# Expert rows gathered block by block, the second expert product in float32, and the scan's B and C rows broadcast from DRAM

## The chip, the cores and the metric

One NeuronCore of one Trainium2 chip runs the whole program. The metric is the device time of one execution in microseconds (us). Engines are named as in the profile: PE (TensorE), DVE (VectorE), ACT (ScalarE), POOL (GpSimd) and SP (SyncE, which here only issues transfers); PEld is PE's weight load. SPq, ACTq and POOLq are the instruction queues of those engines when they issue transfers.

## The reference, cut to what matters

The input is 4096 tokens (16 sequences of 256) of 128 channels. Layer 0 adds a selective scan and a mixture of 8 experts; layer 1 adds a small per-token attention over 16 heads and a second mixture of experts. Both mixtures choose 2 experts per token.

```python
x_bc = einsum('bld,dn->bln', x, W_bc)          # 16 B values, 16 C values per token
B_sel, C_sel = x_bc[..., :16], x_bc[..., 16:]
delta = softplus((x @ W_dt) @ W_dtproj + b_dtproj)
A_bar = exp(delta[..., None] * -exp(A_log))     # one decay per channel and state n
Bx = (delta * x)[..., None] * B_sel[:, :, None, :]
all_h = scan over tokens: h = A_bar * h + Bx
y = sum over n of C_sel[..., n] * all_h[..., n];  y + D_param * x
# experts (each layer): softmax gate, the two best of 8, renormalised
h = gelu(x @ w1[expert] + b1[expert]);  out = h @ w2[expert] + b2[expert]
out = sum over the two chosen of weight * out
# layer 1 attention, per token: softmax(K) over heads with V, softmax(Q) with the result
```

## The kernel before

Tokens lie in 32 tiles of 128, in 8 groups (`GROUPS`) of 4 tiles, 512 tokens. Each engine's program is written out by hand; the engines meet in semaphores (`s_...`), and each executes its own list strictly in order.

**Start of layer 0.** Group by group DVE normalises (L887), PE transposes (L649), ACT copies out (L459), PE multiplies by `wdt` (L673), by `wbc` (L676), by the gate (L656) and by `wdp` (L684), and ACT and DVE make the softplus. `scan_input` on DVE (L995 to L1003) splits the 32 rows of B and C into three bfloat16 parts. ACT and POOL split `w1` and `w2` into float16 high and low halves, and the tokens' rows into high and low (`rows_high`, `rows_low`). SP fills the DRAM table `slots` with empty rows (L324).

**Route and dispatch.** `route(l)` on DVE finds for each of the 8192 (token, choice) pairs a slot, so that the slots of one expert fill whole blocks of 128, 72 blocks in all. POOL then scatters rows to their slots in DRAM: 64 indirect transfers per layer, one tile and one choice each (L425). Only when all have landed does SP load `b2` and the rows of the blocks (L329 to L335).

**Scan.** For each group and each of 16 states n, DVE runs `drive(n+1)` (L1073, one 128x512 product), `scan(n)` (L1082, two instructions) and `weigh(n-1)` (L1091, one product). The rows B_n and C_n that `drive` and `weigh` read lie in PSUM, where PE spreads them to all partitions (`spread`, L690). PE sums the weighed states (`y_sum`, L709). ACT makes the decays of the next group (`decay_of`, L521).

**Blocks.** In groups 2 to 7 one block enters at each of the first 12 steps of a group: PE turns its rows (`block_turn`, L717), ACT copies (`block_in`, L525), PE does the first product in three float16 terms (`block_up`, L732 to L734), ACT applies gelu (L533) and casts to float16 (L539), DVE makes the low half (`block_split`, L1045), PE does the second product from the float16 halves (`block_down`, L744 to L749), DVE adds the two halves of the result (`block_out`, L1050), and POOL scatters it to the table `results` (L431). A row buffer is loaded again only when the block six before it has been scattered (L335). Layer 1 is built alike, with the head work of a group in place of the scan: DVE products (L1208, L1231), PE sums (`head_sum`, L827), groups 0 and 1 without blocks.

**Ends of the layers.** `combine` reads both results of each token (SP, L356) and adds them with their weights on DVE (L970).

Of the kernel before, what the change touches and what calls it, by code (L numbers as in the profile page):

```python
# [37 lines left out]
FIRST = 2  # L38
BPG = BLOCKS // (GROUPS - FIRST)
ROWF = 2 * D + 2  # L40
DRAIN = 5
BACK = 4
HR = 3
DISP = 4
XIN = 4
XR = 6
assert BLOCKS >= 2 * TILES + NE - 1 and BPG % XR == 0 and BPG + DRAIN - 1 <= NS


class Steps:  # L50


    def __init__(self, eng, sem):
        self.eng, self.sem, self.n, self.off = eng, sem, 0, 0
# [5 lines left out]
    def wait(self):  # L60

        self.eng.wait_ge(self.sem, self.off + self.n)
# [4 lines left out]

    @contextmanager
    def loop(self, first, end, per):

        n0 = self.n
        with self.eng.Fori(first, end) as i:
            self.off = (i - first) * per
            yield i
        assert self.n == n0 + per, (self.n - n0, per)
        self.n, self.off = n0 + per * (end - first), 0


def hold_of(eng, held):


    return lambda: None


def build(nc, a, out):
    ctx = ExitStack()
    with ctx:
# [9 lines left out]
        def dram(name, shape, dt):  # L97
# [11 lines left out]
        parts = sb("parts", [P, NTOK], BF16)  # L109
        rows = sb("rows", [P, TILES, ROWF], F16)  # L110
        decay = sb("decay", [P, NS, GC])
        work = sb("work", [P, 8, GC])
        w1h = sb("w1h", [P, 2 * NE * HID], F16)
        w1l = sb("w1l", [P, 2 * NE * HID], F16)
        w2 = sb("w2", [P, 2 * NE, HC, 2, D], F16)
        xrow = sb("xrow", [P, XR, ROWF], F16)
        xrT = sb("xrT", [P, 2, 2 * D], F16)
        hid = sb("hid", [P, 2, HID])
        hid_h = sb("hid_h", [P, HR, HID], F16)
        hid_l = sb("hid_l", [P, 2, HID], F16)  # L120
        res = sb("res", [P, XR, D])
        b1 = sb("b1", [P, 2 * NE * HC])
        idf = sb("idf", [P, P])
        idh = sb("idh", [P, P], F16)
        table = sb("table", [1, 1])
        ones_h = sb("ones_h", [1, P], F16)
        upper = sb("upper", [P, P], BF16)
        ones = sb("ones", [P, P], BF16)
        pick = sb("pick", [96, 2 * NS], BF16)
        wbc = sb("wbc", [P, 96])  # L130
# [13 lines left out]
        count_i = sb("count_i", [P, BLOCKS], I32)  # L144
        count = sb("count", [P, BLOCKS])
        topw = sb("topw", [P, 2, TILES])
        slot = sb("slot", [P, 2, TILES], I32)
# [4 lines left out]
        py = ps("py", [P, GC])  # L152
        px = ps("px", [P, 2 * D], F16)
        ph = ps("ph", [P, HID])
        po = ps("po", [P, GC])

# [4 lines left out]
        s_b2p = sem("s_b2p")  # L161
        s_b2 = sem("s_b2")
        s_stage = [sem(f"s_stage{i}") for i in range(8)]
        s_zeroed = [sem(f"s_zeroed{l}") for l in range(2)]

        s_disp = [[sem(f"s_disp{l}_{i}") for i in range(DISP)] for l in range(2)]
        s_row = [sem(f"s_row{i}") for i in range(XR)]
        s_sent = [sem(f"s_sent{i}") for i in range(XR)]
# [6 lines left out]
        s_held = [sem(f"s_held{i}") for i in range(3)]  # L175
# [8 lines left out]
        s_bc, s_parts = sem("s_bc"), sem("s_parts")  # L184
# [5 lines left out]
        s_rhi = sem("s_rhi")  # L190
        s_rlo = sem("s_rlo")
# [4 lines left out]
        s_bb, s_cb = sem("s_bb"), sem("s_cb")  # L196
# [8 lines left out]
        s_l1, s_gelu, s_hl = sem("s_l1"), sem("s_gelu"), sem("s_hl")  # L205
        s_hh = sem("s_hh")
# [14 lines left out]
        stage = decay_all.rearrange("p (s c) -> p s c", s=8)  # L221
        rows_id = rows[:, :, :].rearrange("p t c -> p (t c)").bitcast(I32).rearrange(
            "p (t c) -> p t c", t=TILES)[:, :, D]
        w2_all = w2[:, :, :, :, :].rearrange("p n c k d -> p (n c k d)")

        rows_all = rows[:, :, :].rearrange("p t c -> p (t c)")
        b2 = rows_all.bitcast(F32)[0:1, 0:NE * D]
        b2_parts = rows_all[0:1, 2 * NE * D:4 * NE * D]

        parts_f = parts[:, :].bitcast(F32)  # L230
        wqkv = parts_f[:, 0:3 * D]
        gb = parts_f[:, 3 * D:5 * D].rearrange("p (k d) -> p k d", k=2)
        fill = xrow[:, 0, :]
        tmp_a = hid_h[:, 0:2, :].rearrange("p r c -> p (r c)").bitcast(F32)
        tmp_b = hid_l[:, :, :].rearrange("p r c -> p (r c)").bitcast(F32)
        yT = work[:, 7, :]
        xTg = work[:, 6, :]
        fill_id = fill[:, :].bitcast(I32)[:, D:D + 1]
# [7 lines left out]
        SMALL = 13  # L246

        def ids_of(r):
            return xrow[:, r, :].bitcast(I32)[:, D:D + 1]
# [10 lines left out]
        def blockno(l, g, j):  # L260

            return (g - FIRST) * BPG + (j + l * BLOCKS)

        def turn(l, g, j):

            return (g - FIRST) * (BPG // XR) + (j // XR + l * (BLOCKS // XR))

        def turned(par):

            return ph[:, :] if par else py[:, :]  # L270

        def xfT(par):

            return tmp_b[:, :] if par else tmp_a[:, :]

        def logs(g):

            return tmp_b[:, :] if g % 2 else tmp_a[:, :]
# [5 lines left out]
        def block_of(i, lag, wrap):  # L284


            j = i - lag
            return j if (j >= 0 or wrap) and j < BPG else None

        def hidden(l, j):  # L290

            return py if l == 1 and j % 2 else ph

        def expert(e, g, j):
            return e.value_load(eid[0:1, col((g - FIRST) * BPG + j)], min_val=0, max_val=NE - 1)


        @block.sync
        def _(e):
# [5 lines left out]
            small = [(wbc[:, 32 * q:32 * q + 32], a["W_bc"]) for q in range(3)]  # L305
# [9 lines left out]
            for i in range(2 * NE):  # L315
                l, n = i // NE, i % NE
                if i >= 8:
                    e.wait_ge(s_wlo, i - 7)
                e.dma_start(stage[:, i % 8, 0:HID], a[f"w1_{l}"][n]).then_inc(s_stage[i % 8], 16)
                e.dma_start(stage[:, i % 8, HID:2 * HID], a[f"w2_{l}"][n]).then_inc(s_stage[i % 8], 16)  # L320

            e.wait_ge(s_const, 1)
            for l in range(2):
                e.dma_start(slots_dram[l].rearrange("(b p) c -> p b c", p=P),  # L324
                            fill[:, :].unsqueeze(1).to_broadcast([P, BLOCKS, ROWF])).then_inc(s_zeroed[l], 16)

            for l in range(2):
                for i in range(DISP):
                    e.wait_ge(s_disp[l][i], 16 * 2 * TILES // DISP)  # L329
                e.dma_start(b2, a[f"b2_{l}"]).then_inc(s_b2, 16)  # L330

                def block_rows(g, j, used):
                    if used:
                        e.wait_ge(s_sent[j % XR], turn(l, g, j) * 16)
                    e.dma_start(xrow[:, j % XR, :], slots_dram[l][bass.ds(blockno(0, g, j) * P, P), :])\  # L335
                        .then_inc(s_row[j % XR], 16)

                for j in range(BPG):
                    block_rows(FIRST, j, l * BPG + j >= XR)
                for g in range(FIRST + 1, GROUPS):  # L340
                    for j in range(BPG):
                        block_rows(g, j, True)
                for r in range(XR):
                    e.wait_ge(s_sent[r], 16 * (l + 1) * (BLOCKS // XR))
# [952 lines left out]
```

## Time and profile before

| | us |
|---|---|
| three runs | 1058.42, 1059.3, 1061.85 (median 1059.3) |
| the profiled execution | 1057.84 |
| its span, first to last instruction | 1056.1 |
| busy in the span: DVE | 839.7 (80%) |
| PE | 689.7 (65%) |
| ACT | 528.1 (50%) |
| POOL | 387.0 (37%) |
| bytes moved by DMA | 58.47 MB, 55 GB/s on average |

The profile is of one execution. Its busy shares are averages over stages with different limits, so they say which engine works most, not which one sets the end of a stage. A group's "mean ns" is the duration of one instruction; successive instructions of an engine overlap by some tens of ns, so a loop's pitch (the distance of equal instructions) is read from starts.

### The profile page before, as it was taken

Reading aid. Unit: us, or ns where it says so; the run is one execution under the profiler, and the core shown is the slowest. Engines: PE = TensorE matmul, PEld = TensorE weight load, DVE = VectorE, ACT = ScalarE, POOL = GpSimd, SP = SyncE. Lnnn points to the kernel's source line nnn. Section 1 sums busy time; section 2 is a strip of 40 time slices with the busy share of each in tenths; the row PEclk is TensorE's granted clock in tenths of the full one; section 3 lists DMA queues with packets and bytes.
Section 4 is the critical chain, followed back from the end, with each engine's and each line's share of the span. In section 5 each row is a group of like instructions: output and inputs, shape, how many; then the busy total and the mean of one; then the engine's idle time right before and its main releaser. Section 6 shows DMA issues by size and latency. Waiting matters only on the chain.

```text
span 1056.1 us, 17046 instructions
## 1 busy us (share of the span) xinstructions
PE 689.7 (65%) x4452; PEld 432.5 (41%) x4452; DVE 839.7 (80%) x1702; ACT 528.1 (50%) x1217; POOL 387.0 (37%) x358
## 2 busy tenths in 40 slices
PE   1883366499898989898812534133687787869670
PEld 0331122154555555554501533122565565647450
DVE  4898999699999999999966764804776859495968
ACT  2567533257676767677504511003565666565630
POOL 1565477613131313131302537872232232333320
PEclk9856598789898989899965556666797977889785
DMA  8359911111010101010050001111111111111108
GB/s 245 97 124 157 162 52 48 49 28 40 19 43 18 38 22 39 20 39 22 25 155 17 1 0 46 43 50 38 29 32 29 35 34 29 33 32 38 35 15 239
DMA packets 80124, 58.47 MB, mean 55 GB/s; under 512 B 9922, under 2 KB 71816, under 8 KB 80036
## 3 DMA queue, kind: packets, MB, share of 16 engines
q1 hardware_dynamic: 67108, 38.42, 17.1%
q0 software_dynamic: 8704, 16.87, 5.1%
q10 hardware_dynamic: 4224, 2.10, 0.7%
q8 instruction: 45, 0.74, 0.3%
q14 instruction: 43, 0.35, 0.1%
HBM read 28.89 MB, written 29.50 MB: 55 GB/s over the span
## 4 chain that ended last, share of the span: by engine, by line
DVE 34%; PE 21%; POOL 13%; ACT 12%; issue 11%; DMA 8%; SPq 1%; ACTq 0%; DVEq 0%; POOLq 0%
POOL slots L425 13%; ACT decay L521 5%; DVE decay L1231 4%; PE pb L827 4%; DVE work L1082 4%; DMA results<-res,xrow 3%; DVE hid_l L1045 3%; DVE x L970 3%; DVE work L1224 3%; DMA xrow<-slots 2%; PE py L709 2%; DVE work L1091 2%; PE po L749 2%; DVE res L1050 2%; PE ph L732 2%
## 5 line engine op out<-in xcount | busy, mean ns | idle before, releaser
L431 POOL DMA_INDIRECT results<-res,xrow x144 | 163.8, 1138 | 465.6 <-DVE res L1050 451.9
L425 POOL DMA_INDIRECT slots<-rows,slot x128 | 137.6, 1075 | 72.2 <-issue 36.0
L1082 DVE TENSOR_TENSOR_SCAN work<-decay,work 128x256 f32<-128x256 f32 x256 | 162.7, 679 | 1.1
L533 ACT ACTIVATE hid<-ph,b 128x128 f32<-128x128 f32 x432 | 123.2, 368 | 70.8 <-PE ph L734 61.4
L709 PE MATMUL py<-work,idf 128*128 128x512 f32 x256 | 140.0, 636 | 1.1 <-DVE work L1091 1.0
L525 ACT COPY xrT<-px 128x256 f16<-128x256 f16 x144 | 53.3, 370 | 146.1 <-PE px L717 145.9
L749 PE MATMUL po<-w,hid_h 128*128 x576 | 122.7, 293 | 0.0
L690 PE MATMUL pb<-parts,pick 96*128 96x512 bf16 x256 | 86.0, 418 | 45.1 <-DVE work L1091 22.9
L748 PE MATMUL po<-w,hid_l 128*128 x576 | 114.3, 234 | 0.0
L1045 DVE TENSOR_TENSOR hid_l<-hid,hid_h 128x512 f16<-128x512 f32 x144 | 98.7, 686 | 17.8 <-ACT hid_h L539 17.6
L1050 DVE TENSOR_REDUCE res<-po 128x128 f32<-128x256 f32 x144 | 59.4, 412 | 64.8 <-PE po L749 64.7
L521 ACT ACTIVATE decay<-big,avec 128x512 f32<-128x512 f32 x128 | 82.5, 712 | 51.3 <-DVE work L1082 51.2
L732 PE MATMUL ph<-xrT,w1h 128*128 128x128 f16 x432 | 94.7, 240 | 14.4 <-issue 9.2
L733 PE MATMUL ph<-xrT,w1h 128*128 128x128 f16 x432 | 94.2, 238 | 0.0
L734 PE MATMUL ph<-xrT,w1l 128*128 128x128 f16 x432 | 94.0, 238 | 0.0
L539 ACT CAST hid_h<-hid 128x512 f16<-128x512 f32 x144 | 89.0, 618 | 4.5
L827 PE MATMUL pb<-decay,idf 128*128 128x256 f32 x256 | 68.6, 421 | 33.0 <-DVE decay L1208 33.0
L1091 DVE TENSOR_TENSOR work<-work,pb 128x512 f32<-128x512 f32 x128 | 86.6, 678 | 3.4 <-PE py L709 3.4
L1073 DVE TENSOR_TENSOR work<-work,pb 128x512 f32<-128x512 f32 x128 | 87.4, 683 | 1.1
L744 PE MATMUL po<-rows,ones_h 1*128 x144 | 42.0, 292 | 56.7 <-DVE res L1050 52.8
L717 PE MATMUL px<-idh,xrow 128*128 128x128 f16 x288 | 43.1, 234 | 52.7 <-DVE rows L1059 31.4
L690 PEld LDWEIGHTS pb<-parts,pick 96*128 96x128 bf16 x256 | 23.9, 103 | 126.2 <-DVE work L1091 51.3
(189 smaller groups left out, 1430.5 us busy)
## 6 DMA issues: line engine op xcount, KB each, us to landing
slots<-xrow SPq DMA_DIRECT2D x2, 4644.0 KB, 50.0
xrow<-slots SPq DMA_DIRECT2D x144, 64.5 KB
decay<-in_w SPq DMA_DIRECT2D x32, 256.0 KB, 3.7
decay<-results SPq DMA_DIRECT2D x16, 256.0 KB, 3.7
big<-results SPq DMA_DIRECT2D x16, 256.0 KB, 4.8
results<-res,xrow POOLq DMA_INDIRECT x144, 2.3
x<-in_x SPq DMA_DIRECT2D x4, 512.0 KB, 6.2
slots<-rows,slot POOLq DMA_INDIRECT x128, 2.4
```

Of the source, the lines that this page charges most:

```text
L425: e.indirect_dma_start(slots_dram[l], bass.IndirectOffsetOnAxis(slot[:, k, t:t + 1], 0), rows[:, t, :], None).then_inc(s_disp[l][i], 16)
L431: e.indirect_dma_start(res_dram[l], bass.IndirectOffsetOnAxis(ids_of(j % XR), 0), res[:, j % XR, :], None, bounds_check=NRES - 1, oob_is_e ...
L521: e.activation(decay[:, n, :], big[:, group(g)], ACT.Exp, scale=avec[:, n:n + 1]).then_inc(s_a, 1)
L533: ins = e.activation(hid[:, j % 2, c * P:(c + 1) * P], hidden(l, j)[:, c * P:(c + 1) * P], ACT.Gelu, bias=b1[:, col(en * HC + (l * NE * HC ...
L690: e.matmul(pb[:, bank, :], pick[:, c + n:c + n + 1].to_broadcast([96, P]), parts[0:96, group(g)], start=True, stop=True).then_inc(ready, 1)
L709: e.matmul(py[:, :], idf[:, :], work[:, 4 + n % 2, :], start=(n == 0), stop=(n == NS - 1))\
L732: e.matmul(o, w1h[:, at], xh, start=True, stop=False)
L748: e.matmul(high, hl, w2_all[:, bass.ds(at, D)], start=False, stop=False)
L749: ins = e.matmul(both, hh, w2_all[:, bass.ds(at, 2 * D)], start=False, stop=(c == HC - 1))
L827: ins = e.matmul(o, idf[:, :], product[:, 0, :, h * HD * HD:(h + 1) * HD * HD], start=(h == 0), stop=(h == HEADS - 1))
L1045: e.tensor_tensor(hid_l[:, j % 2, :], hid[:, j % 2, :], hid_h[:, j % HR, :], ALU.subtract)\
L1082: ins = e.tensor_tensor_scan(work[:, 2 + n % 2, sl], decay[:, n, sl], work[:, n % 2, sl], 0.0, ALU.mult, ALU.add)
```

## The change

- **Rows.** The table `slots`, its zero fill and the 128 scatters of rows go. SP writes the normalised rows to DRAM as they are, float32 (`rows_dram`). The map from pair to slot is inverted on the chip: per 8 pairs-columns (a chunk, 8 chunks per layer) DVE and POOL make one-hot matrices (`lows`, `highs`) and PE multiplies them (`invert`); `rows_at` turns the sum into a row number and a result number for each slot of each block. POOL then gathers the rows of one block with one indirect transfer (`fetch`), six blocks ahead, in turn with the scatters of results (`send`).
- **Blocks.** Two blocks are turned together in float32 into PSUM; ACT rounds to float16 (`block_in`) and DVE takes the rest (`block_low`), once per pair. The second product reads float32 `hid` and float32 `w2`; the cast (L539), the low half (L1045) and the halves of `w2` go, and `block_out` is a copy of 128x128. In layer 0 the blocks are spread over 7, 10 and 5 times 11 ticks of groups 1 to 7 (`TICKS`), with six more ticks after the last step; in layer 1 there are 9 ticks in each of the 8 groups. ACT makes the decays four at a time between the blocks.
- **B and C.** `scan_input` and `spread` go. ACT copies the 32 rows out of PSUM (`c_out`), SP writes them to DRAM (`bc_dram`), and for each of the 128 steps SP loads B_n and C_n of the group to all partitions, 2 x 512 float32 each, into a ring of 4 (`bc_ring`, CR).
- **Heads.** The product of L1231 reads its second operand in the order in which it lies; the transposition is moved to the smaller product L1217. `head_sum` runs in two of the ticks, two quarters in each.

```diff
+        rows_dram = [dram(f"rows{l}", [NTOK, D], F32) for l in range(2)]
+        bc_dram = dram("bc_rows", [2 * NS, NTOK], F32)
-        slots_dram = [dram(f"slots{l}", [BLOCKS * P, ROWF], F16) for l in range(2)]
...
+                    for g in range(GROUPS):
+                        for n in range(NS):
+                            at = g * NS + n
+                            if at >= CR:
+                                e.wait_ge(s_prod, at - CR + 1)
+                            e.dma_start(bc_ring[:, at % CR, :, :], bc_dram.rearrange("(k n) t -> n k t", k=2)[
+                                n:n + 1, :, group(g)].to_broadcast([P, 2, GC]))\
+                                .then_inc(s_c[at % CR], 16)
...
+                def fetch(b):
+                    at = l * BLOCKS + b
+                    if at >= XR:
+                        e.wait_ge(s_xr, (at - XR) // 2 + 1)
+                    e.indirect_dma_start(xrow[:, b % XR, :], None, rows_dram[l],
+                                         bass.IndirectOffsetOnAxis(row_of[:, b:b + 1], 0)).then_inc(s_row[b % XR], 16)
+                def send(b):
+                    e.wait_ge(s_res, l * BLOCKS + b + 1)
+                    e.indirect_dma_start(res_dram[l], bass.IndirectOffsetOnAxis(pair_of[:, b:b + 1], 0), ...)
+                for b in range(AHEAD):
+                    fetch(b)
+                for b in range(BLOCKS):
+                    if b + AHEAD < BLOCKS:
+                        fetch(b + AHEAD)
+                    send(b)
...
+            def lows(l, c):
+                if c >= 2:
+                    e.wait_ge(s_inv, l * CHUNKS + c - 1)
+                for i in range(CHUNK):
+                    q = c * CHUNK + i
+                    e.tensor_scalar(low_one[:, c % 2, i, :], count_h[:, :], at_f[:, 0, q:q + 1], None, ALU.is_equal)
+                ...                # highs(c), by POOL or here, then high_row, 128x576
+            def invert(l, c):      # PE: 16 products 128x128 by 128x72 into po
...
+            def blocks_tick(l, tick, expert):          # PE
+                if (b := block_at(tick, 0)) is not None and b % 2 == 0:
+                    block_turn(l, b)
+                if (b := block_at(tick, 2)) is not None:
+                    block_up(l, b, expert)
+                if (b := block_at(tick, 4)) is not None:
+                    block_down(l, b, expert)
+            def blocks_tick(l, tick):                  # DVE
+                if (b := block_at(tick, 1)) is not None and b % 2 == 0:
+                    block_low(l, b)
+                if (b := block_at(tick, 5)) is not None:
+                    block_out(l, b)
...
             def drive(g, n):
-                e.wait_ge(s_bb, g * NS + (n + 1))
+                at = g * NS + n
+                e.wait_ge(s_c[at % CR], 16 * (at // CR + 1))
-                e.tensor_tensor(work[:, n % 2, :], dx, pb[:, n % 2, :], ALU.mult).then_inc(s_bx, 1)
+                e.tensor_tensor(work[:, n % 2, :], dx, bc_ring[:, at % CR, 0, :], ALU.mult).then_inc(s_bx, 1)
```

## Rows read from the trace of the kernel before

**Rows 1.** Busy time by stage: stretch, length, PE, PEld, DVE, ACT, POOL, clock, DMA.
```profile
22.00:99.00 77.00, 58.29 (x144) 25.10 (x142) 65.69 (x90) 52.37 (x87) 47.05 (x38) 0.70 0.72 136
119.50:533.60 414.10, 341.22 (x2197) 185.96 (x2197) 391.52 (x682) 244.52 (x565) 143.85 (x139) 0.92 0.15 37
727.80:1030.50 302.70, 232.23 (x1896) 176.32 (x1896) 224.77 (x290) 179.43 (x469) 88.59 (x72) 0.83 0.11 30
```

**Rows 2.** Timeline of the start: PE's `wdt` and `wdp` products of groups 0 and 7.
```profile
23.35 1.97 PE L673 MATMUL pb<-xT,wdt 128*64 128x512 f32 x2 [0.67 <-ACT xT L459]
29.65 1.22 PE L684 MATMUL ph<-res,wdp 64*128 64x512 f32 x1
...
86.88 1.97 PE L673 MATMUL pb<-xT,wdt 128*64 128x512 f32 x2
...
91.48 0.69 PE L684 MATMUL ph<-res,wdp 64*128 64x512 f32 x1
```

**Rows 3.** Timeline of the scan: steps without blocks, then with one block each.
```profile
127.50 0.68 DVE L1073 TENSOR_TENSOR work<-work,pb 128x512 f32<-128x512 f32 x1
129.89 0.67 DVE L1073 TENSOR_TENSOR work<-work,pb 128x512 f32<-128x512 f32 x1
...
276.93 1.27 DVE L1082 TENSOR_TENSOR_SCAN work<-decay,work 128x256 f32<-128x256 f32 x2
280.23 1.27 DVE L1082 TENSOR_TENSOR_SCAN work<-decay,work 128x256 f32<-128x256 f32 x2
```

**Rows 4.** DMA issues, whole span and 28 to 60; columns: count, KB each, us to landing.
```profile
x<-in_x SPq DMA_DIRECT2D x4, 512.0 KB, 6.2
decay<-in_w SPq DMA_DIRECT2D x14, 256.0 KB, 2.8
parts<-in_gamma SPq DMA_DIRECT2D x1, 64.0 KB, 3.2
parts<-in_beta SPq DMA_DIRECT2D x1, 64.0 KB, 4.8
bgate<-in_bg SPq DMA_DIRECT2D x1, 4.0 KB, 3.5
b<-in_b SPq DMA_DIRECT2D x2, 16.0 KB, 1.8
slots<-rows,slot POOLq DMA_INDIRECT x128, 2.4
```

**Rows 5.** All DMA in the stretch 16 to 21, while weights stream in.
```profile
DMA packets 1076, 1.96 MB, mean 392 GB/s; under 512 B 120, under 2 KB 120, under 8 KB 1076
```

**Rows 6.** Groups of DVE instructions, whole span.
```profile
L1045 DVE TENSOR_TENSOR hid_l<-hid,hid_h 128x512 f16<-128x512 f32 x144 | 98.7, 686 | 17.8 <-ACT hid_h L539 17.6
L1050 DVE TENSOR_REDUCE res<-po 128x128 f32<-128x256 f32 x144 | 59.4, 412 | 64.8 <-PE po L749 64.7
L1231 DVE TENSOR_TENSOR decay<-work 128x1024 f32<-128x1024 f32 x32 | 64.0, 2001 | 0.3
L1208 DVE TENSOR_TENSOR decay<-work 128x1024 f32<-128x1024 f32 x32 | 38.1, 1221 | 0.3
```

**Rows 7.** Timeline of route and dispatch in layer 1, and its end.
```profile
634.68 0.99 POOL L425 DMA_INDIRECT slots<-rows,slot  x1 [17.61 <-DVE eid L950]
635.98 0.97 POOL L425 DMA_INDIRECT slots<-rows,slot  x1 [0.30 <-issue]
...
727.79 0.40 PE L717 MATMUL px<-idh,xrow 128*128 128x128 f16 x2 [31.41 <-DVE rows L1059]
```

**Rows 8.** The chain of waits in the head stage; columns: start, us, what.
```profile
819.60 1.73 PE pb L827 x8
...
850.33 0.71 issue
851.03 3.09 DMA results<-res,xrow
```

**Rows 9.** Timeline: PE's four float32 gate products of a group, 8 columns each.
```profile
90.60 0.95 PE L656 MATMUL po<-gate,xT 128*128 128x8 f32 x8
```

More of the change, by code:

```diff
@@ L37 @@
 BLOCKS = 72
[L38 to L41, printed above, removed]
+TICKS = ((0, 7, 10, 11, 11, 11, 11, 11), (9,) * GROUPS)
+LATE = 6
+WINDOW = 4
+CR = 4
+BPG = 9
+DRAIN = 6
 BACK = 4
 HR = 3
-DISP = 4
 XIN = 4
-XR = 6
-assert BLOCKS >= 2 * TILES + NE - 1 and BPG % XR == 0 and BPG + DRAIN - 1 <= NS
+XR = 8
+RR = 4
+AHEAD = 6
+PAIRS = 2 * TILES
+CHUNK = 8
+CHUNKS = PAIRS // CHUNK
+POOL_HIGH = (1, 4, 6)
+assert BLOCKS >= 2 * TILES + NE - 1 and all(sum(t) == BLOCKS for t in TICKS) and BLOCKS % XR == 0 and XR % 2 == 0 and BLOCKS % RR == 0
 class Steps:
     def __init__(self, eng, sem):
-        self.eng, self.sem, self.n, self.off = eng, sem, 0, 0
+        self.eng, self.sem, self.n = eng, sem, 0
     def done(self, ins):
@@ L304, in _ @@
                     .then_inc(s_x[i], 16)
-            small = [(wbc[:, 32 * q:32 * q + 32], a["W_bc"]) for q in range(3)]
+            small = [(wbc[:, :], a["W_bc"])]
             small += [(wdt[:, :], a["W_dt"]), (wdp[:, :], a["W_dtproj"]), (gate[:, 0, :], a["gate_0"]),
@@ L532, in block_gelu @@
+            def block_gelu(l, b, expert):
+                at = l * BLOCKS + b
+                en = expert(b)
+                e.wait_ge(s_l1, at + 1)
+                if at >= HR:
+                    e.wait_ge(s_l2, at - HR + 1)
                 for c in range(HC):
-                    ins = e.activation(hid[:, j % 2, c * P:(c + 1) * P], hidden(l, j)[:, c * P:(c + 1) * P], ACT.Gelu,
+                    ins = e.activation(hid[:, b % HR, c * P:(c + 1) * P], ph[:, b % 2, c * P:(c + 1) * P], ACT.Gelu,
@@ new lines, in scan_group @@
+            def scan_group(g, expert, due):
+                for n in range(NS):
+                    if (tick := tick_at(g, n)) is not None:
+                        blocks_tick(0, tick, expert)
+                    if n % WINDOW == 0 and 0 < g * NS + n <= (GROUPS - 1) * NS:
+                        due.extend(range(g * NS + n - WINDOW, g * NS + n))
+                    if due and (tick is None or tick % 2 == 0):
+                        for at in due:
+                            decay_of(at // NS + 1, at % NS)
+                        due.clear()
+                        if g > 0:
+                            table_for(ACT.Gelu)
+                if g == GROUPS - 1:
+                    for tick in range(BLOCKS, BLOCKS + DRAIN):
+                        blocks_tick(0, tick, expert)
@@ L560, in _ @@
                 decay_of(0, n)
-            for g in range(0, FIRST):
-                scan_group(g, False)
-            for g in range(FIRST, GROUPS - 1):
-                scan_group(g, True)
-            scan_group(GROUPS - 1, True, last=True)
+            expert = experts_of(e)
+            due = []
+            for g in range(GROUPS):
+                scan_group(g, expert, due)
             rstd_of(2)
@@ L674, in _ @@
                 if g > 0:
-                    e.wait_ge(s_parts, g)
-                e.matmul(pb[0:96, 2, :], wbc[:, :], xT[:, group(g)], start=True, stop=True).then_inc(s_bc, 1)
+                    e.wait_ge(s_cT, g)
+                e.matmul(pb[0:2 * NS, 1, :], wbc[:, :], xT[:, group(g)], start=True, stop=True).then_inc(s_bc, 1)
                 gate_logits(0, g, xT)
@@ L683, in _ @@
                     e.wait_ge(s_relu, g)
[L684 removed]
+                e.matmul(ph[:, 0, :], wdp[:, :], low, start=True, stop=True).then_inc(s_pre, 1)
             ranks(0)
             e.wait_ge(s_slot, 1)
[L688 to L691 removed]
@@ new lines, in invert @@
+            def invert(l, c):
+                e.wait_ge(s_low1, l * CHUNKS + c + 1)
+                for i in range(CHUNK):
+                    e.matmul(po[:, 0:BLOCKS], low_one[:, c % 2, i, :], high_one[:, c % 2, i, :],
+                             start=(c == 0 and i == 0), stop=False)
+                    ins = e.matmul(po[:, 0:BLOCKS], low_one[:, c % 2, i, :], high_row[:, c % 2, i, :],
+                                   start=False, stop=(c == CHUNKS - 1 and i == CHUNK - 1))
+                ins.then_inc(s_inv, 1)
@@ L950, in route @@
                 e.tensor_scalar(eid[:, :], hit[0:1, :], float(NE - 1), None, ALU.min).then_inc(s_slot, 1)
+                for c in range(CHUNKS if l else 0):
+                    lows(l, c)
                 e.wait_ge(s_expout, l + 1)
```

650 lines of the change are left out of this document (284 added, 366 removed).

## The prediction

> **What bounds the kernel now.** I read the stages first [rows 1], then the timeline inside each, then the chain of waits. The reader is to see a different limit in each stage.
>
> Start, to 119.5 us: PE's clock is at 0.70 of full on the mean. PE, DVE and ACT are busy 58, 66 and 52 of 77 us [rows 1]. DVE's `scan_input` and PE's float32 products take turns: PE's `wdt` product of group 0 starts at 23.35, of group 7 at 86.88, a pitch of 9.08 us a group [rows 2].
>
> Scan, 119.5 to 533.6 (414.1 us): DVE is the limit, busy 391.5 us of it [rows 1]; a step without a block has a pitch of 2.39 us, one with a block 3.30 us, so a block costs 0.91 us of DVE [rows 3], which are its two instructions of 0.69 and 0.41 less their overlap [rows 6].
>
> Dispatch in layer 1: POOL's 64 scatters start at 634.68 at a pitch of 1.30 us, and the first block turns at 727.79 [rows 7]. Head groups 0 and 1 lie in that time, and wait at its end. Then 6 groups with 12 blocks take 302.7 us, up to the first load of results at 1030.5, some 49 us each and a drain; no engine is over 80% busy there (PE 232, DVE 225 us) [rows 1]. In that stage PE's stretch with the sums and DVE's stretch with the head products stand one behind the other, and at each group's end a scatter of results and a load of rows [rows 8].
>
> **The change part by part.** The sum is made against 1057.84, the profiled execution's own time (1.7 us outside its span), which is 1.5 below the median 1059.3.
>
> Start. `scan_input` leaves DVE, `rows_high` and the `w2` casts leave ACT, their partners leave POOL. Zero fill leaves DMA. What stays is PE's list: 23.35 to 29.65 for `wdt`, `wbc`, gate and transposes, then `wdp` of some 2.0, 8.3 us a group at the low clock [rows 2], against 9.08. Seven pitches give 5.5 us; I take -8, for `scan_input` also leaves the tail. Bounds: 0 if PE's order hides it all; 7 x (9.08 - 4.6) = -31 if the clock is full, as in group 7, whose list ran from 86.88 to 91.48 [rows 2]. The added `c_out` is one ACT copy a group where two or more leave; the row writes are 2 MB, where the slots' zero fill goes. Route gets three small instructions: +1, both layers together.
>
> Scan, DVE alone. `block_split` goes, the 0.41 of `block_out` becomes a copy of 128 columns. 512 columns cost 0.69, 256 cost 0.41 [rows 6], so 128 cost 0.28; `block_low` is 256 columns once per two blocks, 0.21. With overlap 0.42 a block in place of 0.91. Each step is then 2.39 + 0.56 x 0.42 = 2.6 on the mean. 128 steps: 333; eight group ends of 2.1 each (three instructions of 0.69): 17; `lows` of eight chunks, about 14. That is 364, 50 below the 414.1 of today.
>
> Scan, the ring. This is the new wait. A slot is free when `weigh(at)` is done, at the end of step at+1, and `drive(at+4)`, first in step at+3, needs it: one step W lies between. If a load takes L from the free slot to the landed rows, the pitch is not W but (L + W)/2 once L is above W. Behind the waiting `drive` on DVE are `scan`, the blocks' instructions and `weigh`, and PE's `y_sum` waits for that. L: a weight load of 256 KB in 2 KB packets lands in 2.8 us [rows 4], and the engines move 392 GB/s in such packets [rows 5], so the other 256 KB add 0.65; handoffs 0.15. L = 3.6 to 3.65, the pitch (3.62 + 2.6)/2 = 3.1, and 128 steps take 397. Group ends and `lows` lie in the waits. Bounds for L: 2.8 (the 256 KB row) gives 2.7; 6.2 (512 KB in 512-byte packets, four at once [rows 4]) gives 4.4. I take 3.1, by the row with the same packets.
>
> On the transfer itself a page speaks against me: the Trainium skill, "DMA: Bandwidth & Descriptors", section "Bandwidth", gives 0.95 us of engine time for 64 KB and 6.15 for 1 MB, an estimate of 3.3 us for 512 KB. By it the pitch would be about 4.1 and the stage 130 us longer than mine. The trace does not agree for unicast rows: 1.96 MB passed in 5 us [rows 5].
>
> Scan, the end. Six ticks follow the last step: first product, gelu, second product, copy, scatter, about 8 us, and SP's loads for `combine` wait for the scatter, about 3 more. +11.
>
> Gathers. `send(b)` and `fetch(b+7)` stand in one POOL list. DVE's `block_out(b)` in tick b+5, then 0.71 to POOL [rows 8], 1.30 for the scatter's issue [rows 7], 2.4 to landing [rows 4]: 4.4 us, and only then PE can turn pair b+6, with both products, and in the scan `y_sum`, queued behind it. PE's tick is about 2.7: turn 0.4, the first product 0.8, the second in float32 four times 0.24 to 0.3 (0.95 for four at eight columns [rows 9]) plus bias, gaps 0.2. So two ticks cannot take less than 4.4 + 0.2 + 0.3 + 2.7 = 7.6. In the scan two ticks have 2.9 steps, 9.0 us, but half of the pairs stand in neighbouring steps; I take +8. Scan in all: 397 + 11 + 8 = 416, +2. ACT gets some six more function table loads a group, where it loses 11 casts and half the copies and was busy 245 of 414 us [rows 1]: hidden, the decays being made a group ahead; without that cover each burst of four would stop DVE.
>
> Dispatch in layer 1. In place of 93.1 us from 634.68 to 727.79: eight chunks (8 one-hots of 128 columns, mostly 8 of 72, one of 576, estimated 0.17, 0.13 and 0.7 each from the slope above, waits 0.3) 2.7 us each, 21; the rest of route and `rows_at` 2.6; POOL and gather 4. With 28 the edit gives -65. Bounds: 1.3 a chunk -76, 4 a chunk -55. But the work of head groups 0 and 1 that hid there is now in the open.
>
> Heads. Eight groups of nine ticks. DVE: L1231 becomes contiguous, by the row of L1208 2.00 to 1.22 [rows 6], 3 us a group; with 0.49 a block DVE has some 27 us a group. PE has nine ticks of 2.7, sums of 4 x 1.73 [rows 8] and products, 34 us at full clock and 40 at the 0.83 of [rows 1]. The gather loop: 4.5 pairs of 7.6 and one to two us of waiting on DVE, 38 to 41. I take 39: 8 x 39 + 10 of drain = 322, against 302.7, +19. Bounds 34 and 48 (PE at half clock).
>
> Sum: 1057.8 - 8 + 1 + 2 - 65 + 19 = 1006.8; with the 1.5 to the median, 1008.
>
> **The rivals.** *Broadcast reads are slow* (other side). All 128 partitions read the same DRAM row. Such loads landed late: `bgate`, 4 KB, in 3.5 against 1.8 for 16 KB of `b`; `beta` 1.6 after `gamma`, though issued 0.5 after it and of only 64 KB [rows 4]. So 128 reads of one row cost 1.3 to 2.1 us, and a ring load has two rows: 2.6 to 4.2 in place of 1.3. L is 4.9 to 6.5, the pitch 3.75 to 4.6, the kernel 83 to 190 us longer: 1090 to 1200, say 1125. For it: these rows. Against: small, mixed with other loads, three cases. It decides from a pitch of 3.5, L = 4.4: there the 50 us gained are spent. The page above names a time with the same result.
>
> *Everything hides* (faster still): clock full in the start (-20), heads at 34 to 35 (-35), broadcast at line rate with pitch 2.95 (-15): 940 to 975, say 955.
>
> *PE or gathers bind the heads*: PE at half clock, 48 a group, +72: 1080. For it: the 0.70 of the start [rows 1]; against: 0.83 in the stage today [rows 1].
>
> **How the numbers follow.** Mine 0.47, own range 980 to 1040; slow broadcast 0.22; everything hides 0.22; PE or gathers 0.09. Range 940 to 1125, which leaves the upper part of the first rival and the far end of the second. No change (0.3% either way is what a measurement of this kernel can tell) lies between cases: 0.03. Faster 0.72 (first and third case and a little of the last), slower 0.25.
>
> **What would show each step.** Starts of `drive` 3.1 us apart in steps without a block, with DVE idle before it, released by the ring's DMA, and a landing near 3.4; over 4.4 my sum is lost. DVE's copy 0.28, `block_low` 0.41. The first gather's turn in layer 1 some 28 us after the expert numbers. Head groups of 39 us, with PE idle before even ticks' turn on the gather. Start of the scan at about 112. Wrong would make it above all the ring load's landing time, then the clock in the heads.

## The result and the profile after

| | before | after |
|---|---|---|
| median of ten runs each, same chip | 1060.26 us (1056.07 to 1063.77) | 1293.65 us (1286.84 to 1303.04) |
| span of the profiled execution | 1056.1 | 1293.0 |
| mean granted clock, whole span | | 0.718 |

The ratio is 1.2212, 95% interval [1.2174, 1.225]: 22% slower, where 1008 us was forecast, and outside the range of 940 to 1125. A ratio here and below is the mean of a kernel's faster runs, those within 1.5% of its fastest, over that of the kernel before, so it need not be the quotient of the medians beside it. By stages, each from its first to its last instruction:

| stage | before | after | change | forecast |
|---|---|---|---|---|
| up to the first product of the scan | 119.5 | 108.7 | -10.8 | -7 (-8, +1 for route) |
| scan with the blocks of layer 0 | 414.1 | 646.3 | +232 | +2 |
| expert numbers to first block turned, layer 1 | 94.1 | 32.8 | -61 | -65 |
| heads with the blocks of layer 1 | 302.7 | 375.5 | +73 | +19 |
| all the rest of the span | | | +4 | 0 |

Two stages hold the whole loss. First their averages. The columns are those of [rows 1], and the three lines answer to its three.

```profile
22.00:88.00 66.00, 51.72 (x140) 19.24 (x140) 19.89 (x41) 44.89 (x72) 18.41 (x16) 0.77 0.42 134
108.70:755.00 646.30, 431.01 (x2072) 271.08 (x2072) 373.58 (x719) 238.34 (x511) 198.26 (x205) 0.71 0.49 115
891.00:1267.00 376.00, 315.89 (x1976) 254.21 (x1976) 197.56 (x292) 134.29 (x373) 143.36 (x141) 0.80 0.09 25
```

DVE's work in the scan fell as forecast, from 391.5 to 373.6 us (364 forecast without waits), and the stage grew all the same: PE is busy 431 of 646 us, DVE 374, and TensorE's granted clock fell from 0.92 to 0.71. No engine is the bound, so what counts are waits. This view of the scan stage lists them, with total, number and longest in us.

```profile
POOL results L429 <- DVE res L1046: 379.3, 66, 33.3
PEld pb L697 <- issue: 178.4, 37, 9.6
ACT xrT L522 <- PE pb L697: 169.4, 30, 12.9
...
DVE work L1086 <- PE pb L686: 130.1, 49, 13.5
PE pb L697 <- issue: 103.8, 25, 8.8
DVE work L1068 <- DMA bc_ring<-bc_rows: 101.2, 64, 3.6
...
PE pb L697 <- DMA xrow<-rows,row_of: 42.9, 6, 7.9
```

L697 is `block_turn`, the transposition of a pair's gathered rows: PE stands idle 147 us before it (103.8 and 42.9). The greater part is put down to "issue", which names no releaser; only 6 of the waits name the gather. L1068 is `drive`, which waits 101 us for the ring. L1086 is `weigh`, which waits 130 us for PE's `y_sum` (L686). One turn of this loop, from the timeline (start, duration, engine, what; idle time before it in brackets):

```profile
425.16 1.02 PE L686 MATMUL pb<-work,idf 128*128 128x512 f32 x2
...
425.52 0.28 DVE L1046 COPY res<-pz 128x128 f32<-128x128 f32 x1
425.72 0.69 DVE L1086 TENSOR_TENSOR work<-work,bc_ring 128x512 f32<-128x512 f32 x1
...
426.61 1.28 POOL L429 DMA_INDIRECT results<-res,pair_of  x1 [9.39 <-DVE res L1046]
...
428.20 0.97 POOL L423 DMA_INDIRECT xrow<-rows,row_of  x1 [0.31 <-issue]
...
431.26 0.69 DVE L1068 TENSOR_TENSOR work<-work,bc_ring 128x512 f32<-128x512 f32 x1 [2.30 <-DMA bc_ring<-bc_rows]
...
432.36 0.66 PE L697 MATMUL pb<-idf,xrow 128*128 128x128 f32 x2 [6.17 <-DMA xrow<-rows,row_of]
...
435.44 2.08 PE L726 MATMUL pz<-w,arena 128*128 x8
437.31 3.47 PE L686 MATMUL pb<-work,idf 128*128 128x512 f32 x4
439.33 0.69 DVE L1086 TENSOR_TENSOR work<-work,bc_ring 128x512 f32<-128x512 f32 x1 [6.20 <-PE pb L686]
...
441.80 1.16 PE L726 MATMUL po<-w,arena 128*128 x8
442.04 0.28 DVE L1046 COPY res<-pz 128x128 f32<-128x128 f32 x1
...
443.13 1.01 POOL L429 DMA_INDIRECT results<-res,pair_of  x1 [11.36 <-DVE res L1046]
444.45 0.97 POOL L423 DMA_INDIRECT xrow<-rows,row_of  x1 [0.30 <-issue]
...
448.18 0.66 PE L697 MATMUL pb<-idf,xrow 128*128 128x128 f32 x2 [4.37 <-issue]
```

Read it as a circle. DVE's copy of a result (425.52) lets POOL scatter it (426.61), and only behind that scatter does POOL's list come to the gather (428.20). Its rows land some 4.1 us later, and PE, idle for 6.17 us, turns them at 432.36. PE then works through its list, first and second product and `y_sum`, and at 439.33 DVE's `weigh`, which had waited 6.20 us for `y_sum`, goes on. The copy of the next pair's first result (442.04) stands 2.7 us further down DVE's list, and the circle closes at 448.18. It took 15.8 us, for one pair of blocks and three scan steps. Its parts: 6.84 from copy to turn, 6.97 on PE, 2.71 on DVE, and the second time 6.14 from copy to turn instead of 4.4 to 4.6. The length is typical, the parts vary: over the 33 such turns of the scan, read from all starts of copies and turns, it is 7.75 us on the mean from copy to turn and 7.73 from turn to copy. The 2.30 us for which `drive` waits for the ring at 431.26 lie beside the gather's way and not in the circle: PE turns the rows a good us later, and `weigh` then waits for PE all the same.

The transfers, in the scan stage (count, KB each, us to landing), which answer to [rows 4]:

```profile
bc_ring<-bc_rows SPq DMA_DIRECT2D x124, 512.0 KB, 5.1
xrow<-rows,row_of POOLq DMA_INDIRECT x72, 4.6
```

So there are two suspects: the gathers, which stand in POOL's list behind the scatters and land in 4.6 us where 2.4 was forecast, and the ring, whose load takes 5.1 us where 3.45 was forecast.

### The profile page after: what moved, and what is told of

It is laid out like the page before. It is cut to its first block and busy times, and to the rows that moved or that the text cites. A ratio compares the mean times of both kernels' runs of the same rounds, so it can differ in the third digit from the quotient of the medians.

```text
span 1293.0 us, 17034 instructions
## 1 busy us (share of the span) xinstructions
PE 839.1 (65%) x4452; PEld 578.7 (45%) x4452; DVE 732.1 (57%) x1776; ACT 459.7 (36%) x1035; POOL 392.5 (30%) x413
## 5 line engine op out<-in xcount | busy, mean ns | idle before, releaser
L429 POOL DMA_INDIRECT results<-res,pair_of x144 | 151.5, 1052 | 601.0 <-DVE res L1046 584.9
L532 ACT ACTIVATE arena<-ph,b 128x128 f32<-128x128 f32 x576 | 164.9, 369 | 278.0 <-PE ph L713 267.7
L686 PE MATMUL pb<-work,idf 128*128 128x512 f32 x256 | 179.3, 819 | 31.7 <-issue 17.4
L423 POOL DMA_INDIRECT xrow<-rows,row_of x144 | 147.7, 1026 | 68.8 <-issue 50.9
L1086 DVE TENSOR_TENSOR work<-work,bc_ring 128x512 f32<-128x512 f32 x128 | 87.7, 685 | 130.1 <-PE pb L686 130.1
L711 PE MATMUL ph<-xrT,w1h 128*128 128x128 f16 x576 | 142.4, 261 | 23.0 <-issue 21.0
L726 PE MATMUL po<-w,arena 128*128 x864 | 148.0, 323 | 0.0
L1068 DVE TENSOR_TENSOR work<-work,bc_ring 128x512 f32<-128x512 f32 x128 | 88.7, 694 | 101.9 <-DMA bc_ring<-bc_rows 101.2
L712 PE MATMUL ph<-xrT,w1h 128*128 128x128 f16 x576 | 142.5, 261 | 0.0
L726 PEld LDWEIGHTS po<-w,arena 128*128 128x128 f32 x864 | 124.8, 222 | 15.9 <-issue 6.1
L697 PE MATMUL pb<-idf,xrow 128*128 128x128 f32 x72 | 21.2, 392 | 151.3 <-issue 103.8
L711 PEld LDWEIGHTS ph<-xrT,w1h 128*128 x576 | 65.7, 114 | 67.3 <-issue 60.3
L686 PEld LDWEIGHTS pb<-work,idf 128*128 128x128 f32 x256 | 58.2, 265 | 83.2 <-issue 42.2
L697 PEld LDWEIGHTS pb<-idf,xrow 128*128 128x128 f32 x72 | 9.8, 187 | 178.5 <-issue 178.4
L1046 DVE COPY res<-po 128x128 f32<-128x128 f32 x108 | 30.5, 282 | 100.6 <-PE po L726 100.3
L712 PEld LDWEIGHTS ph<-xrT,w1h 128*128 x576 | 68.4, 119 | 19.3 <-issue 17.3
L726 PE MATMUL pz<-w,arena 128*128 x288 | 70.9, 424 | 0.0
```

The source lines that it names most:

```text
L423: e.indirect_dma_start(xrow[:, b % XR, :], None, rows_dram[l], bass.IndirectOffsetOnAxis(row_of[:, b:b + 1], 0)).then_inc(s_row[b % XR], 16)
L429: e.indirect_dma_start(res_dram[l], bass.IndirectOffsetOnAxis(pair_of[:, b:b + 1], 0), res[:, b % RR, :], None, bounds_check=NRES - 1, oob ...
L532: ins = e.activation(hid[:, b % HR, c * P:(c + 1) * P], ph[:, b % 2, c * P:(c + 1) * P], ACT.Gelu, bias=b1[:, col(en * HC + (l * NE * HC + ...
L686: e.matmul(py, idf[:, :], work[:, 4 + n % 2, :], start=(n == 0), stop=(n == NS - 1))\
L711: e.matmul(o, w1h[:, w], xh, start=True, stop=False)
L712: e.matmul(o, w1h[:, w], xl, start=False, stop=False)
```

## The experiments

A stage's time is that of the profiled execution. Where a kernel was timed once only, a run is given and no ratio; runs of the last kernel differed by 2.5% among themselves, so single times are read to that. Small differences are read from the stages. The heads repeat well (330.7 to 331.8 us in the eight kernels with gathers seven or eight ahead and the whole second product), the scan less so: with 128 different rows in a split ring it took 397.5 us, less than the 408.7 of the kernel with no reloads at all, so some 10 us between single scans say nothing, and 20 not much.

### One by one: gathers, ring, the reading of one row, the second product

Gathers two blocks further ahead. Everything is computed.

```diff
-AHEAD = 6
+AHEAD = 8
```

> The changed kernel with one constant changed: rows are gathered eight blocks ahead, not six, so no gather stands behind the scatter of a block whose copy comes one tick before the rows are needed. Theory G (the gather queued behind the scatter is the main stop): PE's idle time before the turns of both layers, some 280 us in the scan and 95 in the heads, goes; the scan stage falls from 646 to the ring's own 500 to 520 us, the heads from 376 to about 335, the kernel to 1110 to 1130. Theory R (the ring of B and C rows is the main stop): the scan stays above 600, the heads still gain, the kernel 1230 to 1270. Theory C (PE, at a low clock with float32 products, is the limit): next to nothing, above 1270.

Measured: 1113.84 us, ratio 1.0537 [1.0506, 1.0567]. Scan 511.0 (-135), heads 331.1 (-44). One constant gives back 180 of the 233 us. (The 280 us of idle time in the expectation add PE's and PEld's, which run side by side; PE's own are 147.)

No ring: the first four loads only, the products read what lies there.

```diff
                             at = g * NS + n
                             if at >= CR:
-                                e.wait_ge(s_prod, at - CR + 1)
+                                continue
...
-                e.wait_ge(s_c[at % CR], 16 * (at // CR + 1))
+                e.wait_ge(s_c[at % CR], 16)
```

> The changed kernel without the reloads of the ring: only the first four loads are made, and all 128 steps read those rows (the scan then uses wrong B and C rows from the fifth step on). Theory R: the scan stage falls from 646 to about 400 to 450, the kernel to 1050 to 1100, and the gathers land in 2.5 in place of 3.5 us. Theory G: the turns still wait for the gathers and the scan stays at 550 or more, the kernel 1190 to 1230. Theory C: above 1250.

Measured: 1178.45 us, ratio 1.1148 [1.1115, 1.118]. Scan 531.4 (-115), heads unchanged at 375.9. Gathers in the scan land in 2.5 us instead of 4.6. The scan lies above the 400 to 450 of theory R and below the 550 of theory G. Of the 115 us, 32 fall in the first two groups (135.0 to 102.7 us), and 83 in the six groups after them, where the circle runs. There the way from copy to turn falls from 7.75 to 5.51 us on the mean, the way from turn to copy only from 7.73 to 7.42: 33 turns times 2.24 us are 74 of the 83.

The ring loads as large, in as many packets, from 128 different rows of the input `x` instead of one row for all partitions.

```diff
-                            e.dma_start(bc_ring[:, at % CR, :, :], bc_dram.rearrange("(k n) t -> n k t", k=2)[
-                                n:n + 1, :, group(g)].to_broadcast([P, 2, GC]))\
+                            e.dma_start(bc_ring[:, at % CR, :, :], a["x"].rearrange("(p r) d -> p (r d)", p=P).rearrange(
+                                "p (k c) -> p k c", k=2)[:, :, (at % 4) * GC:(at % 4 + 1) * GC])\
                                 .then_inc(s_c[at % CR], 16)
```

> The changed kernel with each ring load reading 128 different rows of DRAM (2 x 2 KB per partition out of the input x, so wrong values in the scan), same bytes, same packets, same waits. If reading one row 128 times is what makes a load land in 5.1 us: landing 3.5, the ring's pitch (3.7+2.6)/2 = 3.1 in place of 3.95, the kernel 60 to 110 us shorter. If the size alone does it: landing stays at 4.8 to 5.1 and the time within 15 us.

Measured: 1237.86 us, ratio 1.171 [1.1638, 1.1782]. Scan 595.5 (-51), heads 376.7. A ring load lands in 4.1 us instead of 5.1 (3.5 was expected), a gather in 3.6 instead of 4.6. From copy to turn it is 6.52 us on the mean, 1.23 less in each of the 33 turns, 41 of the 51 us. These two lines give the share of the 16 DMA engines' time that the queue of the ring took in the scan, first of the changed kernel, then of this one (columns: bytes in MB, share):

```profile
q1 hardware_dynamic: 33728, 65.02, 43.2%
```

```profile
q1 hardware_dynamic: 33728, 65.02, 35.0%
```

43.2% of 646.3 us over 124 loads are 2.25 us of all engines for a load; 35.0% of 595.5 are 1.68. The bytes and packets are the same, so the reading of one row by all partitions costs a third more.

Half of the second product: two of the four float32 products of a block are left out.

```diff
-                for c in range(HC):
+                for c in range(HC // 2):
                     w = bass.ds(en * HID + (l * NE * HID + c * D), D)
                     ins = e.matmul(outcome(l, b), hid[:, b % HR, c * P:(c + 1) * P], w2[:, w],
-                                   start=False, stop=(c == HC - 1))
+                                   start=False, stop=(c == HC // 2 - 1))
```

> The changed kernel with two of the four float32 products of each block's second expert product left out (half of the hidden units do not count). It takes two times 0.3 to 0.5 us off PE's tick. Theory C (PE bound by float32 at a low clock): heads fall from 376 by 72 x 0.8 = 58 us, the scan by as much, the kernel to 1180. Theories R and G: the tick lies in a loop with the gather, so some of it shows: 20 to 50 us in all.

Measured: 1256.87 us, ratio 1.189 [1.1855, 1.1924]. Scan 626.5 (-20), heads 357.5 (-18). Float32 in the second product isn't what slowed the kernel in the main: half of it is worth less than a sixth of the loss. The granted clock fell with the work (0.80 to 0.73 in the heads), so this is what is left after a slower clock. The second product back in float16 halves was not run.

### In pairs: how the two waits add up

Both the gathers ahead and no ring:

> Gathers eight ahead and no ring reloads (wrong B and C rows from the fifth step on). Both theories: the scan is then DVE's, about 364 to 390 us, the kernel about 970 to 995. If it stays above 1030, a third wait (PE's order with y_sum, ACT's decays) holds the scan.

Measured: 1016.8 us (one run; before 1057.71), scan 408.7, heads 330.7. The scan falls by 237.6, where the gathers alone gave 135 and the ring alone 115. Counted from this kernel, the ring adds 102 (511.0), the late gathers 123 (531.4), both 238 (646.3): they add up, with some 13 us on top. Scan and kernel lie above the 364 to 390 and 970 to 995 that were expected with both waits gone.

Gathers ahead and different rows:

> Gathers eight ahead, ring loads reading 128 different DRAM rows (wrong values in the scan). Landing was 4.1 in place of 5.1 with this source before. Theory R: the pitch is (landing + 0.2 + 2.6)/2, so 0.5 us less a step, the kernel 1114 - 64 = 1050. Theory T gives the same sign but at most the transfer's share.

Measured: 1063.78 us (one run), scan 462.4, landing 4.1. Against 511.0 at a landing of 5.1 that is 0.38 us a step for 1.0 us of landing, near the half that a ring with one step between "free" and "needed" should show; 1050 was expected. Of the 102 us that the ring costs here, reading one row for all takes 49; the other 53 are there with 128 different rows too.

How far ahead is far enough? `AHEAD = 7`:

> The changed kernel with gathers seven blocks ahead, not six. The second gather of a pair then stands behind the scatter of the block one earlier, a tick sooner. Theory G: most of the 180 us come back, the kernel 1115 to 1160. If it takes eight for the gain, the wait was on more than that one scatter: 1200 or more.

Measured: 1127.7 us (one run), scan 520.4, heads 331.8. The first block of the two gives 166 of the 180 us.

### The ring's load cut in two

Gathers ahead, and each ring load is cut in a B and a C transfer. B's half of a slot is free as soon as `drive` has read it, and is waited for by `drive` alone; C's half is loaded three steps behind, and is waited for by `weigh`. Everything is computed.

```diff
+                            for k, at, free in ((0, g * NS + n, s_bx), (1, g * NS + n - 3, s_prod)):
+                                if at >= CR:
+                                    e.wait_ge(free, at - CR + 1)
+                                row = k * NS + at % NS
+                                e.dma_start(bc_ring[:, at % CR, k, :], bc_dram[
+                                    row:row + 1, group(at // NS)].to_broadcast([P, GC]))\
+                                    .then_inc((s_c, s_cc)[k][at % CR], 16)
...
             def weigh(g, n):
+                e.wait_ge(s_cc[at % CR], 16 * (at // CR + 1))
```

> Gathers eight ahead, and each ring load of 512 KB cut into two of 256 KB: the B row's slot is loaded again when drive has read it, the C row's when weigh has, and each has its own semaphore. Same memory, same bytes. Theory R now (with the gather out of the way the scan's 511 us are the ring's latency, one step between free slot and need): each row then has three to four steps, the latency is hidden, the pitch falls from 3.95 to the transfer's own rate or DVE's 2.6 to 3.0, the scan to 375 to 410 and the kernel to 980 to 1015, faster than both kernels. Theory T (the broadcast's throughput is the limit, some 3.9 us for 512 KB): the scan stays near 500, the kernel near 1110.

Measured: 1051.85 us, ratio 0.991 [0.9858, 0.9962]: the first version that isn't slower than the kernel before. Scan 452.0, which is neither the 375 to 410 of theory R nor the 500 of theory T. But a transfer of 256 KB lands in 7.2 us now, and a gather in 8.7:

```profile
DMA packets 40731, 75.26 MB, mean 167 GB/s; under 512 B 6366, under 2 KB 6370, under 8 KB 40688
...
q1 hardware_dynamic: 36144, 65.81, 66.4%
...
bc_ring<-bc_rows SPq DMA_DIRECT2D x251, 256.0 KB, 7.2
xrow<-rows,row_of POOLq DMA_INDIRECT x72, 8.7
```

More transfers are in flight, and each takes longer: 7.2 us for 256 KB, where 512 KB took 5.1. The mean is 167 GB/s. Three kernels ask what this is: half the second product, different rows, and the B half alone (of C only the first four loads).

> Gathers eight ahead, the ring's loads split, and two of the four float32 products of each block's second expert product left out. The heads took 331 us in all three kernels with gathers eight ahead, PE busy 281 of them. Theory P (PE, with its float32 product, is now the limit of the heads): 72 blocks x 2 x 0.25 to 0.35 us off, the heads 285 to 300. If the loop over PE, DVE and POOL holds them: above 320. Kernel 1010 to 1020 by theory P, with a little from the scan.

> As the split ring with gathers eight ahead, but each 256 KB load reads 128 different rows of the input (wrong values in the scan). The split scan took 452 us where 409 are left without any loads. Theory T (reading one row 128 times limits the throughput: some 3.2 us for 512 KB): the scan falls to 410 to 425, the kernel to 1010 to 1025. Theory W (the bytes written to SBUF, or the waits' order in SP's list, whatever the source): the scan stays at 440 or more.

> As the split ring with gathers eight ahead, but the C rows are loaded only for the first four steps and read again after that (wrong values in the scan): half of the loads and bytes. Theories T and W: the throughput no longer limits, the scan at 409 to 420 us, the kernel 1010 to 1020. If it stays near 450, the wait is the latency of the B load itself.

| on top of the split | time, one run each but the first (before 1062.17, beside the first 1057.71) | scan | heads | ring landing | gather landing |
|---|---|---|---|---|---|
| nothing | 1051.85 (six runs) | 452.0 | 331.5 | 7.2 | 8.7 |
| half of the second product | 1012.72 | 432.3 | 311.1 | 7.4 | 8.1 |
| 128 different rows | 1004.83 | 397.5 | 331.4 | 3.5 | 4.4 |
| B only | 1019.82 | 418.4 | 331.2 | 3.2 | 3.6 |

The same bytes from different rows pass at 189 GB/s, land in half the time and take 55 us off the scan. With the B half alone the scan is 418. So after the split the reading of one row was what held the scan, more than PE's work: in the scan that gives 20 us where half of it is left out, little more than single scans scatter. In the heads the same edit gives 20 us too, and there they are clear: 311.1 lies between the 285 to 300 of theory P and the 320 of the loop, so PE's work is part of what holds them.

### Four copies of B and C

If the reading of one address is the cost, copies should help. The rows are stored four times, and the 128 destinations of a transfer read the four copies in turn. Everything is computed.

```diff
-                        e.dma_start(bc_dram[:, group(g)], c_stage[0:2 * NS, g % 2, :]).then_inc(s_cst[g % 2], 16)
+                        for c in range(4):
+                            e.dma_start(bc_dram[c * 2 * NS:(c + 1) * 2 * NS, group(g)],
+                                        c_stage[0:2 * NS, g % 2, :]).then_inc(s_cst[g % 2], 16)
...
-bc_dram[row:row + 1, group(at // NS)].to_broadcast([P, GC])
+bc_dram.rearrange("(c m) t -> m c t", c=4)[row:row + 1, :, group(at // NS)].to_broadcast([P // 4, 4, GC])
```

> As the version with gathers a block ahead and the ring load cut in a B and a C transfer (scan 452 us, 1051.85 us), but each group's B and C rows are written to DRAM in four copies (the prologue's store is issued four times), and a ring transfer's 128 destinations read the four copies in turn, so each address is read 32 times instead of 128. Everything is computed. Theory T (reading one address for all partitions is what holds the ring's throughput, since 128 different rows took the scan to 397.5 us): the scan falls to between 397 and 430, the prologue grows by 0 to 3 us, the kernel takes 1000 to 1035 us and is faster than the kernel before. Rival (what counts is that the four copies of a row, or any few addresses, are read again and again, and four copies are no relief; or the gain of the experiment with different rows came from its longer consecutive reads across memory): scan 445 to 455, kernel 1048 to 1056.

Measured: 1018.79 us (four runs, 1004.55 to 1030.15), before 1059.62, ratio 0.9539 [0.9454, 0.9623]. Scan 418.4, start of the scan 106.5 against 106.0 before the copies. It beats both kernels. (The stages are those of a run of 1019.67 us.) The transfers of its scan stage, to be held against the fence above:

```profile
DMA packets 40730, 75.26 MB, mean 180 GB/s; under 512 B 6366, under 2 KB 6370, under 8 KB 40688
...
q1 hardware_dynamic: 36144, 65.81, 48.3%
...
bc_ring<-bc_rows SPq DMA_DIRECT2D x251, 256.0 KB, 3.4
xrow<-rows,row_of POOLq DMA_INDIRECT x72, 3.6
```

The share times the stage is 202 us of all engines, against 300 with one copy and 210 with 128 different rows (52.7% of 397.5). By this and by the landing (3.4 and 3.5 us) four copies are as good as 128 rows; the scans, 418.4 and 397.5, differ by less than the 25.6 us between the fastest and the slowest run of the four-copy kernel. `drive` has no wait left in either split version (0.4 us idle before it, against 101.9 in the changed kernel); that is the work of the split. What the copies take away stands before `weigh`, the reader of the C half, here in its line for the whole span, with one copy and with four (busy and mean ns, then idle before it):

```profile
L1091 DVE TENSOR_TENSOR work<-work,bc_ring 128x512 f32<-128x512 f32 x128 | 87.6, 684 | 57.5 <-PE pb L690 37.3 <-DMA bc_ring<-bc_rows 20.0
```

```profile
L1094 DVE TENSOR_TENSOR work<-work,bc_ring 128x512 f32<-128x512 f32 x128 | 87.0, 680 | 41.9 <-PE pb L693 41.9
```

The other part stands before the turns, for the gathers land in 3.6 us instead of 8.7: PE's idle time there in the scan falls from 47.5 us (35.0 put down to issue, 12.5 to the gather) to 12.4.

## Why the prediction was wrong

**Right: the prices of instructions.** DVE's copy of a result was forecast at 0.28 us and took 0.28 (L1046); `block_low` 0.41 and 0.40; the head product 1.22 and 1.22; DVE's bare work in the scan 364 and 373.6 busy (364.1 where neither wait is left). The start gave -11 where -7 was forecast. Dispatch gave -61 for -65: one of the eight chunks takes 3.04 us, from 858.57 to 861.61, not 2.7.

```profile
858.46 0.18 DVE L965 TENSOR_SCALAR eid<-work 1x72 int32<-1x72 f32 x1
858.57 1.49 DVE L883 TENSOR_SCALAR arena<-count_h,mask 128x128 bf16<-128x128 bf16 x8
...
861.61 1.39 DVE L883 TENSOR_SCALAR arena<-count_h,mask 128x128 bf16<-128x128 bf16 x8
```

**Wrong, and the larger error: the step "Gathers".** It saw the mechanism, that the gather stands behind a scatter that waits for DVE, and closed the circle too soon: "two ticks cannot take less than 4.4 + 0.2 + 0.3 + 2.7 = 7.6", hence +8 in the scan. The timeline above shows 15.8. Missing were DVE's own list between `weigh` and the next copy (2.71), and the time of PE's `y_sum`, which the prediction named in that stretch and didn't count. PE's part is 6.97 and not 3.2, also because after the idle time it ran at the lower clock (granted 0.50 from 432 to 440: the eight products L726 at 435.44 took 2.08 us, the next eight, at 441.80, 1.16). The way from the copy to the turn was 6.1 to 6.8 here and 7.75 on the mean, not 4.4, since the gather landed in 3.7 to 4.1 us (4.6 in the median of the scan) among the ring's loads and not in 2.4. Each is small; all are in series, and the circle then sets the pace of `y_sum`, `weigh` and the scan. The step cost 123 us in the scan (408.7 to 531.4, without the ring) and 44 in the heads, where it was the "39" of a head group: with the gathers ahead the stage takes 331 us, 9 above the forecast 322.

**Wrong in size: the step "Scan, the ring", term L.** The form of the pitch held: with the gathers out of the way it is 511.0 / 128 = 3.99 us, and (5.1 + 0.2 + 2.6) / 2 gives 3.95. But L was 5.3, not 3.62. The landing of 512 KB is 5.1 us; 4.1 of them are there for 128 different rows too, so 0.65 for the second 256 KB was too little, and 1.0 is the price of one row read by all. The "slow broadcast" rival said that this decides from L = 4.4, and put it at 4.9 to 6.5. Its sign was right, its sizes in part by luck: it charged 1.3 to 2.9 us for the one row read by all (2.6 to 4.2 in place of 1.3; the lower figure comes from no row that is shown), where the runs show 1.0, and the rest of L = 5.3 is there for 128 different rows too. With the gathers ahead, where the ring is what is left, the ring costs 102 us of the scan, of which the one row takes 49, and the kernel takes 1113.84 us, near the rival's 1125. As for the transfer itself, 128 different rows landed in 4.1 us, and the row that I went by gave 3.45. The page that was weighed, the Trainium skill, "DMA: Bandwidth & Descriptors", section "Bandwidth", gave by its estimate of 3.3 us in place of 1.3 a landing of about 5.4. So it was farther off for such a load. That its pitch of 4.1 lies near the 3.99 of the runs is luck, since the runs' landing holds the 1.0 us for one row read by all, of which its table says nothing.

**Wrong in the reckoning: the cases were kept apart.** No rival had two of the waits together. They add up, but not as two waits in one list. With the late gathers, `drive` waits 101 us for the ring in the scan; 65 of them lie between a copy and the turn that it lets go, beside the gather's way, and under 5 between a turn and the next copy. What the ring costs the circle is the gather's landing: its loads hold up the gathers (4.6 us with them, 2.5 without), and that is most of the 83 us in the six groups with the circle. With the gathers ahead the same ring costs about as much by `drive`'s own wait. Idle PE has the lower clock in both cases, which makes each longer.

**The hidden work.** Cast, splits and PE's `spread` did go, and nothing of it was worth time as long as no engine was the bound. When both waits are gone the forecast of the scan (364 of DVE, 11 of end, and waits) comes within reach: 397 to 418 us. The heads hit their 322 within 9 us only with the gathers ahead.

Open is how the 53 us of the scan in the four-copy version in which DVE isn't busy (418.4 against 365.0) divide between `weigh` waiting for PE (41.9 us) and the six ticks at the end; and why one row read by all takes longer, for the profile shows only that it does.

## What to carry to other kernels

When a transfer is put in an engine's list behind one that waits for a result, follow the circle until it comes back to where it began, over every list that it passes (here POOL, the DMA, PE, DVE), and compare its whole length with the work per turn; a circle that is left out of the sum at one engine is underestimated by that engine's whole queue. Issue reads that depend on nothing ahead of writes that do, so far ahead that the write they stand behind is an old one: one block more was worth 166 of 233 us. Waits are tested alone and together, and where one transfer slows another, its cost is looked for in the other's landing too: here the ring's waits stood beside the circle, and its loads cost by the gathers that they held up.

## What the runs showed of the hardware

- **One DRAM row read by all partitions.** 512 KB to 128 partitions: landing 5.1 us and 2.25 us of all 16 DMA engines' time from one row for B and one for C, 4.1 and 1.68 from 128 different rows. With two transfers a step in flight: 256 KB land in 7.2 us from one row, in 3.5 from 128 rows, in 3.4 from four copies. Four copies were enough here.
- **Indirect gathers land late among large loads.** 128 rows of 512 bytes land in 2.5 us with no ring, 4.6 with it, 3.6 when the ring reads different rows, 8.7 when two ring transfers a step from one row are in flight.
- **Waiting costs twice on PE.** Two of the PE passes of float32 `y_sum`, 512 columns each, take 1.02 us at 425.16 in the timeline, where the granted clock is 1.00; four take 3.47 at 437.31, where it is 0.50, after PE had been idle for 6.17 us and busy again for 5. The granted clock of the scan went from 0.71, the mean over both levels of 1.2 and 2.4 GHz, to 0.82 with the gathers ahead and to 0.88 where the ring is gone too, with no work of PE taken away.
